# An eight-phase cross-attention kernel on one Trainium2 core: undivided softmax in cross attention, ranks computed in another phase, and the feed forward's first rows prepared at the end of gated attention

**Profiler page.** The page is one execution under the profiler, slowest core; times in us unless marked ns, Lnnn a source line. Parts: engine busy times, 40 slices in busy tenths (PEclk is TensorE's granted clock), DMA queues, the critical chain, the costliest instruction groups (busy, mean ns, idle before and its releaser), DMA issues. The chain is left out here.

```text
span 1212.9 us, 32719 instructions
## 1 busy us (share of the span) xinstructions
PE 1096.6 (90%) x12588; PEld 952.4 (79%) x12588; DVE 752.6 (62%) x1462; ACT 544.5 (45%) x1073; POOL 432.3 (36%) x582
## 2 busy tenths in 40 slices
PE   4899999899989789889868887799979999998998
PEld 3799999799978656666645554699957999996998
DVE  4656545466648776887858996566625544554665
ACT  2565556332234235545536664233226556653231
POOL 3633433111134433243246776322234454331000
PEclk7999999999999899999999999899989999999999
DMA  6222322210011000000011110311112332221000
GB/s 234 46 44 50 80 43 43 72 49 5 5 28 35 10 2 3 3 2 3 1 37 37 49 53 36 110 55 51 36 44 54 79 69 61 52 58 21 18 26 26
DMA packets 56705, 52.40 MB, mean 43 GB/s; under 512 B 4552, under 2 KB 49168, under 8 KB 56528
## 3 DMA queue, kind: packets, MB, share of 16 engines
q1 hardware_dynamic: 54784, 47.21, 15.4%
q0 software_dynamic: 1632, 4.46, 1.2%
q10 hardware_dynamic: 240, 0.06, 0.0%
HBM read 26.28 MB, written 8.65 MB: 29 GB/s over the span
## 5 line engine op out<-in xcount | busy, mean ns | idle before, releaser
L513 POOL TENSOR_TENSOR p_e<-p_e,p_inverse 128x1024 f32<-128x1024 f32 x64 | 122.2, 1911 | 233.2 <-DVE p_inverse L509 233.1
L493 DVE TENSOR_REDUCE p_top<-psum 128x16 f32<-128x1024 f32 x64 | 77.9, 1217 | 126.6 <-PE psum L923 122.9
L452 PE MATMUL psum<-p_xh,w_h 128*128 128x256 f32 x528 | 151.2, 286 | 4.5 <-ACT p_keys L1018 1.7
L454 PE MATMUL psum<-p_xh,w_l 128*128 128x256 f32 x528 | 149.2, 282 | 0.0
L453 PE MATMUL psum<-p_xl,w_h 128*128 128x256 f32 x528 | 149.0, 282 | 0.0
L452 PEld LDWEIGHTS psum<-p_xh,w_h 128*128 128x128 f32 x528 | 100.9, 191 | 9.3 <-DVE p_xl L419 2.1
L534 ACT ACTIVATE p_pt<-psum 128x512 f32<-128x512 f32 x128 | 70.3, 594 | 79.2 <-PE psum L525 79.2
L452 PE MATMUL psum<-w_h,p_hid_h 128*128 128x256 f32 (+1 forms) x358 | 103.6, 289 | 0.3 <-DVE x L2401 0.3
L453 PEld LDWEIGHTS psum<-p_xl,w_h 128*128 128x128 f32 x528 | 100.9, 191 | 0.1
L454 PEld LDWEIGHTS psum<-p_xh,w_l 128*128 128x128 f32 x528 | 100.9, 191 | 0.0
L453 PE MATMUL psum<-w_l,p_hid_h 128*128 128x256 f32 (+1 forms) x358 | 100.9, 282 | 0.0
(11 more groups left out here) (238 smaller groups left out, 2989.7 us busy)
## 6 DMA issues: line engine op xcount, KB each, us to landing
p_vals<-p_staged SPq DMA_DIRECT2D x64, 256.0 KB, 4.7
w_raw<-in_w SPq DMA_DIRECT2D x24, 256.0 KB, 3.8
w_raw<-in_w SPq DMA_DIRECT2D x8, 536.0 KB, 3.7
w_raw<-in_w SPq DMA_DIRECT2D x8, 384.0 KB, 3.4
sorted_in<-x SPq DMA_DIRECT2D x17, 128.0 KB, 1.8
sorted_out<-x SPq DMA_DIRECT2D x17, 128.0 KB, 1.7
raw_w<-in_w SPq DMA_DIRECT2D x4, 512.0 KB, 7.0
out<-x SPq DMA_DIRECT2D x8, 256.0 KB, 2.1
```

The costliest lines, as they stand in the source:

```text
L452: pe.matmul(out, sh, mh, start=start, stop=False)
L454: return pe.matmul(out, sl, mh, start=False, stop=stop)
L493: dve.tensor_reduce(self.top[:, k, :], self.scores(k), AX.X, ALU.max).then_inc(self.top_done, 1)
L513: pool.tensor_tensor(self.e[:, k], self.e[:, k], wide(self.inverse[:, k, :], 2, SEQ), ALU.mult)\
```

**Starting point.**

- median of three runs: 1214.0 us (1213.71 to 1215.76)
- the profiled execution's own time: 1214.77 us
- its span in the profile: 1212.9 us
- mean granted TensorE clock: 0.977 of full speed
- TensorE (PE) busy: 1096.6 us, 90%
- VectorE (DVE) busy: 752.6 us, 62%
- ScalarE (ACT) busy: 544.5 us, 45%
- GpSimd (POOL) busy: 432.3 us, 36%

**Reference program.**

```python
# L0 and L3: gated cross attention (16 heads of 64) and feed forward
attn = softmax(where(mask, q @ k.T, neg_inf))
x = x + tanh(attn_gate) * (attn @ v) @ Wo
h = layernorm(x, ln_ff_g, ln_ff_b)
x = x + tanh(ff_gate) * (gelu(h @ W1) @ W2)

# L2, the layer with experts: self attention, cross attention (16 heads of 8), experts
vm[:, :-1] = (types[:, :-1] == 1) & (types[:, 1:] == 1)    # which expert a token belongs to
p = softmax(scores.astype(float32), axis=-1)
out = einsum("bhqk,bhkd->bhqd", p, v)
hidden = hidden + out_heads_joined @ cdense_w
x = hidden + where(vm, mlp(h, v_gate, v_up, v_down), mlp(h, l_gate, l_up, l_down))
```

**Change tried.** In cross attention the exponentials are no longer summed and divided ahead of the weighing. TensorE also multiplies them with a pattern of ones (`per_head`), which puts each head's sum beside its output; VectorE takes the reciprocal and multiplies; ScalarE makes the high part and GpSimd the low part of the output. The low part of the normalised rows moves from VectorE to GpSimd, and stands with the outputs' low part ahead of the scatter and of the weight split. Fewer filler matmuls are issued. The ranks are computed in self attention instead of in the setup. The first block's rows of each feed forward are normalised, turned and split in the tail of the gated attention before it.

```diff
@@ setup @@
-            pe.wait_ge(types_set, 4)
-            for i, kind in enumerate((is_v, is_o)):
-                done = pe.matmul(core.psum[:, 5, i * P:(i + 1) * P], kind[:, :], ones[:, :], start=True, stop=True)
-            done.then_inc(summed, 1)
-            pe.wait_ge(total_kept, 1)
...
-            dve.wait_ge(summed, 2)
-            chained(dve.tensor_copy(count[:, :], core.psum[:, 6, 2 * TILES:2 * TILES + 1]))
...
-            dve.tensor_tensor(core.rank[:, :], rank_v[:, :], rank_o[:, :], ALU.add).then_inc(ranked, 1)
             for c in range(1, n_chunks):
                 part = slice(c * wc, (c + 1) * wc)
                 dve.wait_ge(w_high, c + 1)
@@ gated_attention: GpSimd, TensorE, ScalarE, VectorE @@
+            front.norm.invert(pool, 0)
...
                 project_out(t, 0, range(4, PAIRS))
+                if isinstance(t, int):
+                    front.turned.transpose(pe, 0)
                 project_out(t, 1, [0, 2, 4, 6, 1, 3, 5, 7]).then_inc(ring_o.full_of("wo"), 1)
...
                 finish_block(NB - 1)
+                keep_clock(pe, core, 1, 5)
...
+                act.wait_ge(turned.split_done, NB + 1)
+                front.turned.scale(act, 0)
...
             def tail():
-                for k in range(BT):
-                    outputs(NB - 1, k)
+                front.norm.stats(dve, 0)
+                outputs(NB - 1, 0)
+                dve.wait_ge(ring_x.full_of("xt"), ring_x.filled("xt", NB))
+                front.norm.normalise(dve, 0)
+                outputs(NB - 1, 1)
+                front.turned.split(dve, 0)
                 residual(NB - 1)
@@ feed_forward: GpSimd, TensorE, ScalarE, VectorE @@
-                norm.invert(pool, 0)
...
-                keep_clock(pe, core, 7, 10)
-                turned.transpose(pe, 0)
-                keep_clock(pe, core, 7, 8)
                 up(0)
...
-                turned.scale(act, t)
+                if not first(t):
+                    turned.scale(act, t)
...
-                norm.stats(dve, 0)
-                norm.normalise(dve, 0)
-                turned.split(dve, 0)
@@ self_attention: TensorE's head and tail, VectorE's head and tail @@
+                sum_types()
-                keep_clock(pe, core, 7, 6)
+                keep_clock(pe, core, 6, 4)
...
+                pe.wait_ge(total_kept, 1)
                 keep_clock(pe, core, 7, 6)
...
-                keep_clock(pe, core, 3, 14)
+                rank_types()
+                keep_clock(pe, core, 2, 10)
...
+                dve.wait_ge(summed, 1)
+                dve.tensor_copy(totals[:, :, :], psum[:, 7, 0:2 * P]).then_inc(total_kept, 1)
...
+                rank_rows()
                 for k in range(BT):
                     outputs(NB - 1, k)
@@ Softmax of cross attention @@
+class Undivided(Softmax):
...
+    def divide_output(self, dve, t, k, job, n):
+        at = self.core.psum[:, self.ring.bank(job), :]
+        dve.wait_ge(self.ring.full_of(job), self.ring.filled(job, t))
+        dve.wait_ge(self.out_low, BT * t + k + 1)
+        dve.reciprocal(self.inv[:, k, :], at[:, n:2 * n]).then_inc(self.inv_done, 1)
+        dve.wait_ge(self.inv_done, BT * t + k + 1)
+        dve.tensor_tensor(self.out[:, k, :], at[:, 0:n], self.inv[:, k, :], ALU.mult).then_inc(self.ring.empty_of(job), 1)
+
+    def high(self, act, t, k, job, dst):
+        act.wait_ge(self.ring.empty_of(job), self.ring.drained(job, t))
+        act.activation(dst, self.out[:, k, :], ACT.Copy).then_inc(self.out_high, 1)
...
+    def low(self, pool, t, k, dst, high):
+        pool.wait_ge(self.out_high, BT * t + k + 1)
+        pool.tensor_tensor(dst, self.out[:, k, :], f32(high), ALU.subtract).then_inc(self.out_low, 1)
@@ cross_attention, GpSimd @@
             def late(t):
                 bring_context(t)
                 norm.invert(pool, t + 1)
-                following.split(pool, t, cleared)
+                if t:
+                    low_outputs(t - 1)
+                turned.low(pool, t + 1)
                 if t >= 2:
                     scatter(t - 2)
-                soft.divide(pool, t, 0)
-                soft.divide(pool, t, 1)
+                following.split(pool, t, cleared)
@@ cross_attention, TensorE @@
+                for e in range(2):
+                    for s in range(4):
+                        done = pe.matmul(psum[32 * s:32 * s + 32, ring2.bank(job), P:2 * P], per_head[:, e, :, :, :],
+                                         pt[:, k, 2 * s + e, :], start=e == 0, stop=e == 1)
                 done.then_inc(ring2.full_of(job), 1)
...
             def project_out(t):
-                for k in range(BT):
-                    pe.wait_ge(ring2.empty_of(f"av{k}"), ring2.drained(f"av{k}", t))
+                pe.wait_ge(soft.out_low, soft.low_ready(t, BT - 1))
...
                 pe.wait_ge(soft.less_done, BT * u - BT + 1)
-                keep_clock(pe, core, 0, 8)
+                keep_clock(pe, core, 0, 4)
                 project_queries(u)
-                keep_clock(pe, core, 1, 3)
+                keep_clock(pe, core, 1, 2)
...
-                keep_clock(pe, core, ring_x.bank("xt"), 4)
+                keep_clock(pe, core, ring_x.bank("xt"), 2)
@@ cross_attention, ScalarE @@
             def step(u):
                 keep_queries(u)
+                soft.exp(act, u - 1, 1)
                 keep_probabilities(act, core, ring2, pt, u - 1, 0)
                 norm.scale_rows(act, u + 1)
...
-                soft.exp(act, u, 1)
                 spread_keys(u + 1)
@@ cross_attention, VectorE @@
                 outputs(u - 1, 0)
                 keep_values(copy, 1, u, 0)
-                soft.sums(dve, u, 0)
                 outputs(u - 1, 1)
                 keep_values(copy, 1, u, 1)
-                turned.low(dve, u + 1)
                 spread_keys(u + 1)
-                soft.sums(dve, u, 1)
                 residual(u - 1)
```

More of the change, by code:

```diff
@@ L183, in __init__ @@
         self.spare = sb("spare", [P, 3])
-        self.phase_sems = []
+        self.phase_sems, self.front_sems = [], []
+        self.ahead, self.front = False, None
         self.begun = nc.alloc_semaphore(name="begun")
@@ L211, in sem @@
     def sem(self, name):
-        self.phase_sems.append(self.nc.alloc_semaphore(name=name))
-        return self.phase_sems[-1]
+        kept = self.front_sems if self.ahead else self.phase_sems
+        kept.append(self.nc.alloc_semaphore(name=name))
+        return kept[-1]
     def end_phase(self):
@@ L219, in end_phase @@
         self.nc.all_engine_barrier()
-        self.phase_sems = []
+        self.phase_sems, self.front_sems = self.front_sems, []
     def col(self, name, rows=P):
@@ L232, in weight, with placer @@
             a += w
-    def placer(self, n):
-        at = [self.low_end[n]]
+    def placer(self, n, start=0):
+        at = [max(self.low_end[n], start)]
         def place(name, shape, dt=F32):
@@ L244, in place @@
             return t
+        place.end = lambda: at[0]
         return place
@@ L446, in low_of_bank, with __init__ @@
             done.then_inc(self.ring.empty_of(job), 1)
+class Front:
+    def __init__(self, core, make):
+        core.ahead = True
+        self.ring, self.norm, self.turned = make()
+        core.ahead = False
+        self.end = 0
 def three(pe, out, stationary, moving, start, stop):
@@ L514, in divide, with __init__, begin, low_ready @@
             .then_inc(self.ready, 1)
+class Undivided(Softmax):
+    def __init__(self, core, n, place, ring, read_job, head_cols, banks=(0, 2)):
+        super().__init__(core, n, place, ring, read_job, banks)
+        self.inv, self.out = (place(s, [P, BT, head_cols]) for s in ("inv", "out"))
+        self.ready = self.exp_done
+        self.inv_done = core.sem(f"s{n}_inv")
+        self.out_high = core.sem(f"s{n}_out_high")
+        self.out_low = core.sem(f"s{n}_out_low")
+    def divide_output(self, dve, t, k, job, n):
[8 more added lines that the diff above has]
+        act.activation(dst, self.out[:, k, :], ACT.Copy).then_inc(self.out_high, 1)
+    def begin(self, pool):
+        pool.sem_inc(self.out_low, BT)
+    def low_ready(self, t, k):
+        return BT + BT * t + k + 1
+    def low(self, pool, t, k, dst, high):
+        pool.wait_ge(self.out_high, BT * t + k + 1)
+        pool.tensor_tensor(dst, self.out[:, k, :], f32(high), ALU.subtract).then_inc(self.out_low, 1)
 def turn_probabilities(pe, core, soft, ring, t, k):
@@ L571, in setup @@
     onehot = place("onehot", [SEQ, P])
[L572 to L577, removed]
     tables_sb = place("tables", [P, NCOLS - KEPT])
@@ L587, in setup @@
     w_high, ctx_high, steps, rope_done = core.sem("w0_high"), core.sem("ctx_high"), core.sem("setup_steps"), core.sem("rope_done")
-    tanh_done, zeroed = core.sem("tanh_done"), core.sem("pad_zeroed")
+    tanh_done, zeroed, sel_done = core.sem("tanh_done"), core.sem("pad_zeroed"), core.sem("sel_done")
```

(104 more changed lines are left out.)

25 lines of the change are left out of this document (removed).

**Outcome.** New time over old: 1.0064, so slower.

The kernel became slower: 1223.23 us (median of 9 runs, 1220.63 to 1225.14) against 1215.44 us for the kernel before in the same session. The ratio is 1.0064, 95% interval 1.0052 to 1.0076. The kernel before had been measured at 1214.0 us when the forecast of 1207 us, between 1191 and 1216 us, was made. The profiled execution took 1224.73 us, with a span of 1222.9 us and a mean granted clock of 0.965, against 0.977 before.

What follows compares the result with a forecast made beforehand. The prediction took a loop through GpSimd to set cross attention's round. Feed forward -10.5, setup -4, self attention +1.5 and cross attention +7 gave -6 us, 1208 us; it predicted 1207 us, between 1191 and 1216 us.

Steps and rivals of the forecast that it cites:

- The loop in cross attention: Cross attention: low parts, split, scatter, next copies and inverse follow one another through GpSimd and set a 15.7 us round.
- 7.2 + 0.8 + 1.6 + 6.1 = 15.7 us: Cross attention round: copies to rows' high part, reciprocal and wider weighing, two low parts on GpSimd, weight split and scatter.
- 1.6 us more in six rounds: Cross attention: a 15.7 us round against 14.1 us before, plus 10 us in all.
- the tail: Cross attention's tail: loses sums and division, minus 3 us.
- 0.8 us for reciprocal and wider weighing: Cross attention: the time these two add to a round's loop, 0.8 us.
- Feed forward: Both feed forwards: first rows' chain moves under gated attention's last output projection, 5.2 us each, minus 10.5 us.
- Setup: Setup: VectorE no longer waits 2.38 us for the ranks' matmuls or runs their eight small steps, minus 4 us.
- Self attention: Self attention: the ranks' work moved there costs perhaps 1.5 us, mostly hidden behind filler.
- The strongest way to the slower side: Cross attention: reciprocals, hops and split stretch the loop to 17 us every round, adding 12 us, 1220 us; slower 0.13.

**Why the prediction was wrong.**

The main cause of the measured outcome is the order of GpSimd's work in cross attention. The low parts of the outputs and of the normalised rows stand there ahead of the scatter and the next weights' split, so the inverse for the next rows stands behind 6.1 us of that work; in each full round TensorE waited 3.2 us or a little more for it, and a full round went from 15.2 to 18.4 us (from 14.1 to 16.7 us with the short last interval in the mean). With only that order put back (split, scatter, then the low parts) a full round took 13.7 us, cross attention 128.3 us instead of 154.0 us, and the kernel 1197.6 us, a ratio to the kernel before of 0.9849 (0.9832 to 0.9867) instead of 1.0064 (1.0052 to 1.0076). With that order the new cross attention is 10.7 us shorter than the old one in the same surroundings (139.0 us); which of its parts gives that was not separated. The place of the low parts in one engine's queue took the gain and more.

Point by point:

- **The loop in cross attention was forecast, the size of one stretch of it was not.** The prediction named a loop through GpSimd and priced a round at 7.2 + 0.8 + 1.6 + 6.1 = 15.7 us; a full round in the kernel after took 18.0 to 19.0 us, the one taken apart here 18.0 us (703.42 to 721.43 us). The 6.1 us for scatter and split were right (704.7 to 710.8 us), and the two low parts took 1.7 us for 1.6. The step that failed is 7.2 + 0.8 = 8.0 us from the context copies to the rows' high part with reciprocal and wider weighing. In that round the loop does not close there but through the last output's high part, which ended 10.2 us after the copies began (710.77 to 720.94 us). With the removed filler matmuls put back these 10.2 us were 8.75 us (706.57 to 715.32 us), a full round took 16.6 us, and the mean granted clock over the rounds was 0.98 instead of 0.89. So about 1.4 us of the error is TensorE's clock, for which the sum had no term: behind the wait that the loop opens, the turn and the weighing took 1.08 us where they take 0.62 to 0.65 us at the upper level. The other 0.75 us are reciprocal, multiply and wider weighing, which cost this path about 1.5 us and not 0.8: with that filler the rows' high part too ended 8.55 us after the copies began, against 7.2 us before, as ScalarE makes it behind the first output's high part, and the last output's came 0.2 us later. That the mean over all seven intervals with this filler was 15.7 us, the forecast number, is chance.
- **The base of the comparison was wrong too.** "1.6 us more in six rounds" set the price of one full round against 14.1 us, the mean of six rounds of 15.2 us and a last interval of 7.5 us. Against 15.2 us the priced loop would have cost 0.5 us a round, some 3 us and not 10. This error went towards the outcome and hid part of the one above. Measured were 18.2 us over the seven intervals, 2.8 us of them in the last, in which no next rows are prepared. There 3 us less had been booked for the tail. The head gave back 3.2 us instead (33.8 to 30.6 us from the phase's mark to the first residual), which had not been forecast, and the phase ended 14.8 us longer where 7 us was forecast.
- **The reciprocal was underpriced.** "0.8 us for reciprocal and wider weighing" covered less than the reciprocal alone, which took 0.96 us on 128 columns (0.25 us on 16). In the timeline of the kernel after the last output's stands in the loop; from its start to the end of that output's high part it was 1.6 us. The Trainium skill, "VectorE: DVE Perf Modes", section "First, the fixed hardware budget", describes reciprocal as an iterative divide with a repeat count of 8; the trace is in line with that, as the reciprocal of 128 columns took 0.96 us and the multiply of the same 128 columns 0.29 us.
- **Feed forward: right.** Forecast -10.5 us for both, as the first rows' preparation moves under the phase ahead; the two phases lost 5.7 and 6.0 us and the gated attentions ahead of them changed by +1.0 and -0.3 us, together -11.0 us.
- **Setup: nearly right, with an unforeseen term.** Forecast -4 us, as VectorE no longer waits for the ranks there; measured -3.3 us. VectorE's three weight splits began 4.6 us earlier but took 4.81 us instead of 3.49 us: the first took 2.54 us where one takes 1.21 us, and it began while GpSimd ran its own split, from 14.47 us for 2.36 us. It took 2.53 to 2.54 us in three more kernels with the same setup; no run kept the two apart.
- **Self attention: wrong.** Forecast +1.5 us for the ranks' work there, "mostly hidden behind filler"; measured +4.2 us. In the tail a step of 17 columns took 1.74 us beside GpSimd's division instead of 0.23 us, and with the other steps it held the first output's low part back by 0.9 us. TensorE then waited and its clock fell for most of the rest of the tail. With these steps moved behind the outputs the phase was 3.0 us shorter and the kernel took 1219.9 us. The Trainium skill, "SBUF — State Buffer", section "SBUF: two separate sides", says that GpSimd and VectorE, where VectorE runs in a mode with two ports or reads two SBUF inputs, share a port pair as an exclusive lock, and that whoever starts first holds it for the whole instruction. By that rule the small step, if it runs in such a mode, waits for the division's end; the trace agrees, as the division ends at 608.57 us and the step at 608.61 us.
- **Memory gate: not forecast at all.** Its code is unchanged, and it took 4.2 us longer: in its head TensorE waits about 2.8 us twice in both kernels, and the granted clock stayed at 1.00 before and was 0.50 to 0.80 in most of the first 12 us after. Filling the waits brought the clock back in the second of them and took 2.4 us off the phase, of which other kernels with the phase untouched showed up to 2.0 us. The length of the wait alone did not decide it, as the clock stayed up through 2.89 us before and fell behind 2.76 us after. It fell in the kernel after and in all five variants of it that were run, whose phase begins 8.0 to 9.3 us earlier; why was not settled. The Trainium skill, "TensorE: Matmul & The Clock Gate", section "What's actually happening", says that the activity window is free-running, so that one kernel can start with more or fewer slow matmuls; that would fit, and no run here shows it, as none moved the phase in time alone.

The strongest way to the slower side, in the prediction's words a loop of 17 us in every round and 1220 us, is near the measured 1223 us, and it had been given a chance of only 0.13; the range ended at 1216 us, below it. The nearness is in part luck. By its own terms 1.3 us more in six rounds are 8 us, not the 12 us that it added, the full rounds were 18.0 to 19.0 us, and about half of the miss came from other phases. The sum of what was missing is 7.8 us in cross attention, 4.2 us in the memory gate, 2.7 us in self attention, 1.2 us in the experts and 0.7 us in the setup, less 0.5 us in the feed forwards: 16.1 us, which takes the forecast change of -6 us to the +10 us between the two profiled spans.

**What to carry to other kernels.**

When work moves to an engine that is less busy on average, write down that engine's queue for one round and ask which of its results the next round waits for: those come first, and work with slack (here a weight split of 3.6 us and a scatter of 2.3 us) goes behind them, or into the time in which the engine waits for its inputs. Follow such a loop to the instruction that the queue reaches last, here the second output's low part, and compare a round with full rounds and not with a mean that holds a short last one. The same goes for small steps put ahead of something that TensorE waits for. And price a new wait of TensorE twice, once for its length and once for the slower matmuls after it; filler placed ahead of the wait helped here against the second only.

**What the runs showed of the hardware that had not been expected.**

- A VectorE instruction on 17 columns, reading and writing SBUF, took 1.74 us while GpSimd ran a multiply of 1.90 us that had begun 0.2 us earlier, and 0.23 us when GpSimd was idle. A weight split of VectorE took 2.54 us beside one of GpSimd and 1.21 us alone.
- In the unchanged memory gate the granted clock stayed at 1.00 through TensorE waits of 2.65 and 2.89 us before the change, and stood at 0.50 in stretches behind waits of 2.81 and 2.76 us after it, so the length of a wait alone did not decide.
